# Signs of w2 made by VectorE instead of GpSimd, with a new order of the work on four engines

## The diff under test

The signs of w2 leave GpSimd's list; signs(w) on VectorE makes either, and signs(1) stands behind ternary_w1(1). The lists of TensorE, ScalarE, VectorE and GpSimd get a new order; the semaphores and what each call does stay. The number of warming products at the start goes from 32 to 31 and behind the convolution from 15 to 12. The Exp table is warmed as ScalarE's second call and no longer at its end. SyncE's list stays. The diff, in the order TensorE, ScalarE, VectorE, GpSimd; a line of dots stands where a list goes on unchanged:

```diff
--- before.py
+++ after.py
...
 spread_poles()
-keep_warm(ps_x2, 5)
+keep_warm(ps_x2, 6)
 ffn_transpose(0)
-keep_warm(ps_x2, 3)
 total(0)
-keep_warm(ps_x2, 7)
+keep_warm(ps_x2, 10)
+ffn_up(0, 0)
+keep_warm(ps_x2, 1)
+ffn_transpose(1)
 total(1)
-ffn_up(0, 0)
-ffn_transpose(1)
 ffn_up(0, 1)
-keep_warm(ps_x2, 7)
-down_first(0, 0)
+keep_warm(ps_x2, 4)
 ffn_up(1, 0)
 ffn_up(1, 1)
+down_first(0, 0)
 ffn_transpose(2)
...
 ffn_up(2, 0)
+ffn_up(2, 1)
 ffn_transpose(3)
-ffn_up(2, 1)
 down_first(1, 0)
...
 down_first(2, 1)
+down_first(3, 0)
 down_last(2, 1)
 mix_transpose(0)
-down_first(3, 0)
 down_last(3, 0)
...
 down_last(3, 1)
+mix_transpose(1)
 v_hi(0)
-mix_transpose(1)
 v_lo(0)
...
 v_hi(1)
+v_lo(1)
 mix_transpose(2)
-v_lo(1)
 x1_hi(1)
...
 add_u(1)
-keep_warm(ps_x1, 3)
+keep_warm(ps_x1, 2)
 project_out(0)
-keep_warm(ps_x1, 1)
 project_out(1)
+keep_warm(ps_x1, 5)
 project_out(2)
-keep_warm(ps_x1, 11)
+project_out(3)
+keep_warm(ps_x2, 5)
 z_transpose(0)
 z_transpose(1)
-project_out(3)
 project_out(4)
...
 gate_up(1, 1)
+z_transpose(3)
 gate_up(1, 2)
-z_transpose(3)
 gate_down(0)
...
 gate_up(2, 2)
+ffn_transpose(4)
 gate_up(3, 0)
...
 gate_up(3, 2)
-ffn_transpose(4)
 gate_down(2)
...
 ffn_up(6, 0)
+down2_split(4, 1, 1)
+down2_split(4, 1, 2)
 ffn_up(6, 1)
-down2_split(4, 1, 1)
 down2_wide(5, 0)
-down2_split(4, 1, 2)
 ffn_transpose(7)
...
 clear_taps(0)
+warm_table(0, ACT.Exp)
 clear_taps(1)
+decays()
 clear_taps(2)
 clear_taps(3)
-clear_taps(4)
-decays()
+v_powers()
 q_powers()
-clear_taps(5)
-clear_taps(6)
 weight_sum(0)
 ffn_split_hi(0)
-v_powers()
-clear_taps(7)
+warm_table(1, ACT.Gelu)
 weight_sum(1)
-warm_table(1, ACT.Gelu)
+clear_taps(4)
 ffn_gelu(0, 0)
+ffn_split_hi(1)
 ffn_gelu(0, 1)
-ffn_split_hi(1)
 ffn_gelu(0, 2)
 ffn_gelu(0, 3)
+clear_taps(5)
 ffn_gelu(1, 0)
-ffn_split_hi(2)
 ffn_gelu(1, 1)
 ffn_gelu(1, 2)
+ffn_split_hi(2)
 ffn_gelu(1, 3)
+clear_taps(6)
+clear_taps(7)
 ffn_gelu(2, 0)
-ffn_split_hi(3)
 ffn_gelu(2, 1)
 ffn_gelu(2, 2)
+ffn_split_hi(3)
 ffn_gelu(2, 3)
...
 ffn_gelu(3, 3)
+warm_table(2, ACT.Gelu_apprx_tanh)
 mix_split_hi(0)
-warm_table(2, ACT.Gelu_apprx_tanh)
 mix_split_hi(1)
...
 mix_norm(3)
+copy_v(1)
 mix_split_hi(2)
-copy_v(1)
 split_xvT(0)
...
 store_x2(1)
+store_x2(2)
 split_xvT(3)
+store_x2(3)
 last_tap(0)
-store_x2(2)
-store_x2(3)
 last_tap(1)
...
 z_split_hi(1)
+square(4)
 gate_gelu(0, 0)
 z_split_hi(2)
-square(4)
+square(5)
 gate_gelu(0, 1)
-square(5)
 gate_gelu(0, 2)
...
 gate_gelu(1, 1)
+z_split_hi(3)
 gate_gelu(1, 2)
-z_split_hi(3)
+z_split_hi(4)
 gate_gelu(2, 0)
-z_split_hi(4)
 gate_gelu(2, 1)
 gate_gelu(2, 2)
+ffn_split_hi(4)
 gate_gelu(3, 0)
...
 gate_gelu(3, 2)
-ffn_split_hi(4)
 warm_table(3, ACT.Gelu)
...
 ffn_gelu(7, 3)
-warm_table(0, ACT.Exp)
 
...
 
-def signs():
-    dve.wait_ge(w1_loaded, 16)
-    dve.tensor_scalar(sign[:, 0, :], w1s[:], 0.0, 0.5, ALU.is_ge, ALU.subtract).then_inc(signs_ready, 1)
+def signs(w):
+    raw, loaded, done = ((w1s, w1_loaded, signs_ready), (w2s, w2_loaded, signs2_ready))[w]
+    dve.wait_ge(loaded, 16)
+    dve.tensor_scalar(sign[:, w, :], raw[:], 0.0, 0.5, ALU.is_ge, ALU.subtract).then_inc(done, 1)
 
...
 aggregate(FFN1, 0)
+spread_decays()
 ffn_norm(0)
-spread_decays()
-signs()
+signs(0)
 row_stats(FFN1, 1)
...
 threshold(0)
+ffn_split_lo(0)
 ternary_w1(0)
+ffn_norm(1)
 ternary_w1(1)
-ffn_split_lo(0)
-ffn_norm(1)
-threshold(1)
+signs(1)
 row_stats(FFN1, 2)
-ternary_w2()
 aggregate(FFN1, 2)
 row_stats(FFN1, 3)
+threshold(1)
 ffn_split_lo(1)
+ternary_w2()
 aggregate(FFN1, 3)
 ffn_norm(2)
+ffn_split_lo(2)
 ffn_norm(3)
-ffn_split_lo(2)
+ffn_residual(0)
+row_stats(MIX, 0)
+aggregate(MIX, 0)
 sum_states()
-ffn_residual(0)
 impulse_rows()
 impulse_skip()
+ffn_split_lo(3)
 impulse_high()
-row_stats(MIX, 0)
-aggregate(MIX, 0)
-ffn_split_lo(3)
 impulse_low()
...
 norm_shift(2)
+mix_split_lo(1)
 norm_shift(3)
 input_variance()
-mix_split_lo(1)
 gate_xv(0)
 transpose_xv(0)
+input_shift()
 mix_split_lo(2)
-input_shift()
 gate_xv(1)
...
 split_last_xvT()
+scan(0)
 add_tap(0, 1)
-scan(0)
 scan(1)
-add_tap(1, 1)
+add_tap(0, 0)
 state_lo_part(0)
 state_lo_part(1)
-add_tap(0, 0)
+add_tap(1, 1)
 add_tap(1, 0)
...
 gate_y(0)
+gate_y(1)
 turn_y(2)
-gate_y(1)
+turn_y(3)
 gate_y(2)
-turn_y(3)
-add_first(0)
+gate_y(3)
 turn_y(4)
...
 z_norm(0)
-gate_y(3)
 gate_y(4)
+add_first(0)
 add_first(1)
...
 glu(0, 1)
+z_norm(2)
 glu(0, 2)
-z_norm(2)
 glu(1, 0)
+z_split_lo(3)
 glu(1, 1)
 glu(1, 2)
-z_split_lo(3)
 z_norm(3)
...
 glu(2, 2)
+ffn_split_lo(4)
 glu(3, 0)
 glu(3, 1)
+ffn_norm(5)
 glu(3, 2)
-ffn_split_lo(4)
-ffn_norm(5)
 mixer_add(2)
...
 
-def signs_w2():
-    pool.wait_ge(w2_loaded, 16)
-    pool.tensor_scalar(sign[:, 1, :], w2s[:], 0.0, 0.5, ALU.is_ge, ALU.subtract).then_inc(signs2_ready, 1)
-
 def state_inputs():
...
 pool.memset(q_mat[:], 0.0).then_inc(q_zeroed, 1)
+pool.memset(brow[:], 0.0).then_inc(brow_zeroed, 1)
 decay_args()
...
 inverse_root(FFN1, 1)
-signs_w2()
-pool.memset(brow[:], 0.0).then_inc(brow_zeroed, 1)
+bias_second()
+inverse_root(FFN1, 2)
+bias_first()
+inverse_root(FFN1, 3)
 q_low()
-bias_second()
-bias_first()
-inverse_root(FFN1, 2)
-inverse_root(FFN1, 3)
 mixer_weights()
 state_inputs()
+taps_in(0)
+taps_in(2)
 x2_high()
-x2_low()
-taps_in(2)
-taps_in(0)
 taps_in(1)
 inverse_root(MIX, 0)
+inverse_root(MIX, 1)
 taps_high()
-inverse_root(MIX, 1)
 narrow_w2()
...
 taps_low(0)
-gate_weights()
 inverse_root(MIX, 2)
...
 split_xvT_lo(0)
+x2_low()
+gate_weights()
 gate_high()
+split_xvT_lo(1)
 gate_low()
-split_xvT_lo(1)
 split_xvT_lo(2)
...
```

## The computation

```python
def ternary(w):                       # W1 512x128, W2 128x512
    scale = max(mean(abs(w)), 1e-8)
    return clip(round(w / scale), -1, 1)          # so: sign(w) where |w| > scale / 2, else 0

def ffn(x):
    h = gelu(x @ ternary(W1).T + b1)
    return h @ ternary(W2).T + b2

def attn(u):
    z = rmsnorm(u) @ in_proj.T                    # 3 x 128 channels
    z = causal 3-tap filter of z along the tokens + bias
    x2, x1, v = split(z)
    h[t] = sum over 16 poles of residue * exp(log_pole * t)
    y = (causal convolution of x1 * v with h + x1 * v * D_skip) * x2
    y = y @ out_proj.T + u
    zm = rmsnorm(y)
    return y + (gelu_tanh(zm @ l1.T) * (zm @ l2.T)) @ l3.T

x = x + 0.5 * ffn(layernorm(x))
x = x + attn(layernorm(x))
x = x + 0.5 * ffn(layernorm(x))
```

## Where the time went without the edit

| what | value |
|---|---|
| median of 3 runs | 77.92 us |
| lowest and highest | 77.70, 78.56 us |
| the profiled execution | 77.79 us |
| its span, first to last instruction, slowest core (7) | 76.0 us |
| TensorE busy | 69.5 us (92%), 782 matmuls |
| VectorE busy | 60.4 us (79%) |
| ScalarE busy | 50.8 us (67%) |
| GpSimd busy | 43.8 us (58%) |

### One profiled run, no edit

The page is one execution under the profiler, slowest core; times in us unless marked ns, Lnnn a source line. Parts: engine busy times, 40 slices in busy tenths (PEclk is TensorE's granted clock), DMA queues, the critical chain, the costliest instruction groups (busy, mean ns, idle before and its releaser), DMA issues.

```text
span 76.0 us, 2162 instructions; the slowest of 8 cores (74.9 to 76.0 us)
## 1 busy us (share of the span) xinstructions
PE 69.5 (92%) x782; PEld 59.8 (79%) x782; DVE 60.4 (79%) x191; ACT 50.8 (67%) x131; POOL 43.8 (58%) x67
## 2 busy tenths in 40 slices
PE   3997999499999999999999999999999999987970
PEld 2624777497989998998898887999999997865960
DVE  4947997886998759677599689888997899879750
ACT  3999899067554769999980045495326896765960
POOL 5779299999999948790300034059233059677600
PEclk9999999999999999999999999999999999999999
DMA  0485992032128325900000000000000000000422
GB/s 13 101 207 196 402 317 105 17 55 35 25 37 94 46 42 91 155 0 0 0 9 0 9 0 0 0 0 9 0 0 4 0 0 0 0 9 0 138 75 63
DMA packets 12678, 4.29 MB, mean 56 GB/s; under 512 B 10998, under 2 KB 11896, under 8 KB 12668
## 3 DMA queue, kind: packets, MB, share of 16 engines
q1 hardware_dynamic: 12660, 4.15, 22.4%
q10 hardware_dynamic: 8, 0.01, 0.1%
HBM read 3.07 MB, written 0.56 MB: 48 GB/s over the span
## 4 chain that ended last, share of the span: by engine, by line
PE 59%; POOL 12%; DVE 12%; issue 5%; ACT 5%; DMA 4%; SPq 1%; ACTq 0%; POOLq 0%
PE bank L420 8%; DMA small_in<-smalls 4%; PE bank L358 4%; PE bank L609 4%; PE bank L597 3%; PE bank L595 3%; PE bank L596 3%; POOL rstd L1401 3%; PE banks L531 3%; PE bank L463 3%; PE bank L469 3%; PE bank L464 3%; PE bank L572 3%; DVE xn L1021 3%; PE bank L519 3%
## 5 line engine op out<-in xcount | busy, mean ns | idle before, releaser
L420 PE MATMUL bank<-w_wide,h 128*128 128x128 f32 x84 | 12.6, 286 | 0.0
L801 ACT ACTIVATE h<-banks,small_in 128x256 f32<-128x256 f32 x23 | 9.6, 482 | 4.3 <-PE banks L399 4.3
L1401 POOL TENSOR_TENSOR rstd<-mv,mhalf 128x2 f32<-128x2 f32 x12 | 8.6, 715 | 6.6 <-DVE mv L1015 6.4
L420 PEld LDWEIGHTS bank<-w_wide,h 128*128 128x128 f32 x84 | 10.7, 192 | 0.1
L363 PE MATMUL bank<-ones_h 128*128 128x256 f16 x47 | 9.1, 349 | 1.3 <-DVE ones_h L1236 1.3
L1410 POOL TENSOR_TENSOR r_z<-z_ss,mhalf 128x2 f32<-128x2 f32 x4 | 3.0, 748 | 12.0 <-ACT sq L856 12.0
L363 PEld LDWEIGHTS bank<-ones_h 128*128 128x128 f16 x47 | 5.6, 125 | 4.2 <-issue 1.5
L872 ACT ACTIVATE g<-bank 112x256 f32<-112x256 f32 x12 | 4.6, 384 | 6.1 <-PE bank L597 6.1
L1021 DVE TENSOR_SCALAR xn<-xres,mv,rstd 128x128 f32<-128x128 f32 x16 | 6.3, 434 | 2.2 <-POOL rstd L1401 2.2
L595 PE MATMUL bank<-zT_hi,l_hi 128*112 128x256 f16 x24 | 6.5, 273 | 0.0
L597 PE MATMUL bank<-zT_hi,l_lo 128*112 128x256 f16 x24 | 6.5, 273 | 0.0
(11 more groups left out here) (169 smaller groups left out, 211.5 us busy)
## 6 DMA issues: line engine op xcount, KB each, us to landing
mlpw<-mlp_w SPq DMA_DIRECT2D x1, 592.0 KB, 7.7
mixw<-mix_w SPq DMA_DIRECT2D x1, 576.0 KB, 6.5
t_mat<-impulse_dram SPq DMA_DIRECT2D x4, 128.0 KB, 4.0
out<-xres SPq DMA_DIRECT2D x3, 128.0 KB, 2.1
xres<-x SPq DMA_DIRECT2D x2, 128.0 KB, 2.8
w_raw<-w1t SPq DMA_DIRECT2D x1, 256.0 KB, 3.3
w_raw<-w2t SPq DMA_DIRECT2D x1, 256.0 KB, 5.7
res_rows<-residue_rows SPq DMA_DIRECT2D x1, 256.0 KB, 5.8
```

What stands on the lines that cost most here:

```text
L420: mm = pe.matmul(o, h32[:, n % 2, f, cut], w2_wide[:, f, :], start=False, stop=last and f == fs[-1])
L801: act.activation(h32[:, n % 2, f, :], ps, ACT.Gelu, bias=bias, scale=2.0).then_inc(gelu_done, 1)
L1401: pool.tensor_tensor(rstd[:, which, span(i)], mv[:, which, span(i), 1], mhalf[:, span(i)], ALU.pow)\
```

## Timing with the edit

The kernel now needs 1.5% less time.

The changed kernel takes 76.44 us (median of 4 runs, 76.37 to 76.57) against 77.81 for the kernel before on the same chip: ratio 0.985, 95% interval 0.981 to 0.989. The profiled execution took 76.57; its slowest core is now core 0. The forecast was 76.6.

A forecast was written before the change was run, and what follows sets the result against it. GpSimd's queue was taken to bound the start, with further time at the dip behind the convolution and the tail. Terms 0.6 + 0.2 + 0.05 + 0.3 = 1.15 off 77.79 gave 76.6 us; range 75.6 to 77.9.

The forecast's parts named there:

- Start, 0.6: First stage up to up(3,0): 0.6 us won, at 20.45 for 21.02; ends -0.3 and 1.4.
- rival (a): Start: GpSimd's operations miss ffn_norm(3), so the start keeps 1.2 us; 76.0 us in all, chance 0.23.
- GpSimd's queue is the bound: Start: GpSimd's signs of w2 (1.95), low part of q (1.27) and b2 steps until 14.34 hold up TensorE.
- The lock: VectorE and GpSimd: their shared port pair is held for a whole instruction; xn(3)'s second tile waits for v_all, until 17.7.
- q and the taps, nothing: Transfers up to Toeplitz: q's start 2.4 us later, yet 2.3 us of cover remains, so no time is lost.
- The mixer: Between the start and the convolution: the start's 0.6 us isn't lost there; no gain of its own in the sum.
- Behind the convolution 0.2: VectorE's gap before z_norm(0) closes as project_out(1) comes sooner: 0.2 us won at gate_up(0,0), ends 0 and 0.3.
- second-ffn entry 0.05: Before the Gelu load: ffn_split_hi(4) leaves (0.3), but ffn_transpose(4), 0.22, now precedes gate_up(3,2): 0.05 us won.
- Tail, 0.3: Second ffn's end: gelu(6,0) starts 0.8 us sooner after both splits move up; 0.3 us won, ends 0 and 0.7.
- the lower branch (0.25): Tail: if GpSimd's h_lo(6,0) goes before VectorE's hidden_hi(6), low split 7 is 0.25 us sooner, otherwise 0.65.
- Rival (b): Start: on a late clock VectorE becomes the bound, start -0.3, rest 0.55: 77.5 us; chance 0.24 with its like.
- Rival (c): ScalarE's start: Abs needs another table, two loads of 1.28 before gelu(0,0): 78.4 us; chance 0.09 with anything else slower.

The follow-up runs named there:

- e11: Changed kernel with the old order behind the convolution, on TensorE (add_u(1) to project_out(4)) and VectorE (turn_y(0) to add_first(0)): 76.83 us, ratio 0.987.
- e9: Changed kernel with v_all later on GpSimd, sum_states, impulse_rows and impulse steps later on VectorE, and ffn_split_lo(7) ahead of hidden_hi(6): 75.94 us, ratio 0.976.
- e12: e9 with sum_states and impulse_rows moved on VectorE to behind mix_split_lo(0) and its statistics: 76.81 us, ratio 0.990.
- e6: Changed kernel with GpSimd's q_low moved to behind inverse_root(MIX, 0): 80.87 us, ratio 1.035.

## Afterwards

### Why the prediction was right in size, and where its steps missed

- **Start, 0.6.** Measured 0.59 between the slowest cores, up(3,0) at 20.44 as forecast, and the steps to it are there on core 0: the pair from 15.91 to 17.67 (forecast 15.8 to 17.7), down_first(1,0) at 18.06 (18.15). Transpose 2 (14.5) was 14.74. The hold of xn(3) is shown: caught cores end late, and with v_all moved they are caught no more. That both the forecast and rival (a) came true, by core, was not foreseen: I worked in times of core 7, which then was not caught and won 2.44 (18.59 for 21.03), while the mean over the cores is 0.98. The 0.3 us that I named as deciding it is the cores' own difference, above all in when their clock rose. The time of the kernel is that of the slowest core, so one caught core of eight is enough for the forecast's number, and rival (a) would have needed all eight to slip through; that the match is within 0.01 is luck. At the last residual the mean core won 1.48 and the slowest 1.18.
- **"GpSimd's queue is the bound", and the signs as its cure, missed.** The wait was real, but it covered another: take the signs alone away and q_low meets ffn_norm(1), 0.28 at up(3,0) and 0.2% in all, hardly clear of the scatter. The change's start comes from the order, q_low behind root 3 above all: that move and the sum of the states behind the residual, added to the signs, bring up(3,0) to 19.09 in the mean, no later than the whole change (19.51), and with the signs still on GpSimd in the new order the gain is the same. That the sum of the states stood in front of low split 3 I had seen, but gave no share of the gain. I had worked through the final order only, so the sum came out while the part that earns it was named wrongly.
- **The lock.** The Trainium skill, page "SBUF — State Buffer", section "SBUF: two separate sides", says the shared pair is held for the whole instruction. For v_all and q_low the trace agrees (1.32 for a tile of 0.3 that starts with v_all; 1.31 for the pair). For the signs it doesn't: 0.33 for the second tile inside their 1.94, and the measurement decides. The rows of before had it: the xn pair at 10.23 took 0.59 inside the signs of 9.81 to 11.76. Had I set these side by side, I would have known that the signs on GpSimd held next to nobody and that what replaces them might.
- **q and the taps, nothing.** Right: no wait, at least 3.7 us of cover on core 0 where I had 2.3. The mixer, which I left at nothing, gave 0.17 between the slowest cores; in the mean it is 0.09, and the cores differ more than that among themselves (21.9 to 22.5).
- **Behind the convolution 0.2, second-ffn entry 0.05.** 0.18 came, and 0.15 went back in the stretch from gate_up(0,0) to the Gelu load, the gated mlp that I had called neutral and the second-ffn entry. With the old order behind the convolution that stretch takes 12.21 (e11): 0.10 of the 0.15 goes with that part, and the new order of the gated mlp and the entry costs 0.05 where I had forecast 0.05 won. No wait of TensorE in that stretch explains either. Both terms together are worth 0.03.
- **Tail, 0.3.** Measured 0.39, gelu(6,0) 0.77 sooner behind the Gelu load; GpSimd's low part did go first, as in the lower branch (0.25), but low split 7 came 0.39 sooner.
- **Rival (b)** occurred on no core of the changed kernel's profiled execution, but on core 6 of e11, whose start is in the same order; there the start stood at 0.0 against the slowest core of before, for the forecast -0.3. **Rival (c), extra loads for Abs,** is out: weight_sum(1) at 9.49 runs right behind the Gelu load, with no load of its own. The Trainium skill, page "ScalarE: Activation LUTs", section "Table sets: the hidden batching unit", says that abs is in every set; the trace agrees.

Between the slowest cores the misses nearly cancel: mixer +0.17, entry and convolution -0.22, tail +0.09. That is luck, too.

### What to carry to other kernels

A wait that goes uncovers what it hid: before crediting an edit, ask which operation moves up into the freed slot and whom it meets there. On several cores, look at the spread and not only at the slowest: an order whose outcome depends on a 0.3 us race pays the worse branch somewhere. The best version (e9) won some 0.6 us on the slowest core over the changed kernel and hardly 0.2 on the mean one. It moved v_all out of the race, but what evens its cores isn't shown: e12, with the same start, lies up to 2.0 apart. Where totals scatter by 0.4 us, measure an edit over the stretch it touches.

### What the runs showed of the hardware

- What holds VectorE depends on GpSimd's operation: v_all, q_low, the taps' low parts and the high taps (0.85 for a tile of 0.34 in e9) hold it throughout; the signs, of 1.94, for 0.3 at their start and in before on four cores for 0.3 near their end. VectorE's operations that read a bank (low split 3 at 17.76 beside v_all, 0.42, and mix_split_lo(0) at 24.00 beside the low taps, 0.41, core 0 of e9) and its statistics (a pair 0.49) aren't stretched beside them. What in the signs makes the difference wasn't tried.
- The moment of TensorE's rise from the lower to the upper level differed between the cores of one execution by 2.7 us (9.6 to 12.3) under the same program. The four latest cores are those that met v_all, and reached up(3,0) 1.35 later in their mean.
- In e6 TensorE waited at Toeplitz on all eight cores (1.1 to 4.0 us) and was granted 0.50 on all of them for some 3.4 us, on core 2 from 42.0 to 45.4; no version without such a wait has that in the mixer.
- The impulse's transfer of 32 KB landed in 1.9 to 2.1 us in the changed kernel and in 3.1 to 5.4 in e6; the taps behind it pay for that.
